# Keys of four attention heads: one masked VectorE operation in place of four ScalarE operations

## The diff under test

VectorE makes all four masked copies of the keys in one operation, (keys + bias) x mask, with the keys and the mask broadcast; it stands in VectorE's step behind the additions for V and ahead of the copy of att_T. The four ScalarE operations, and the bias by head that they used, are gone.

```diff
@@ scalar, attention_step
-                        act.wait_ge(k_bias_ready, 1)
+                        act.wait_ge(qk_bias_loaded, 16 * R * 2)
                     nc.scalar.activation(q_T[:], qkT[:, 0:P], ACT.Identity, bias=qk_bias[:, 0:1]).then_inc(q_ready, 1)
-                    for h in range(CLASS_HEADS):
-                        last = nc.scalar.activation(k_by_head[:, h, :], qkT[:, P:2 * P], ACT.Identity,
-                                                    bias=k_bias[:, h:h + 1], scale=head_mask[:, h:h + 1])
-                    last.then_inc(k_ready, 1)
@@ vector
-            def bias_by_head():
-                dve.wait_ge(qk_bias_loaded, 16 * R * 2)
-                nc.vector.tensor_scalar(k_bias[:], head_mask, qk_bias[:, 1:2], None, ALU.mult).then_inc(k_bias_ready, 1)
+            def keys_by_head(n):
+                dve.wait_ge(q_ready, n + 1)
+                if n == 0:
+                    dve.wait_ge(qk_bias_loaded, 16 * R * 2)
+                nc.vector.scalar_tensor_tensor(
+                    out=k_by_head[:], in0=qkT[:, P:2 * P].unsqueeze(1).to_broadcast([P, CLASS_HEADS, P]),
+                    scalar=qk_bias[:, 1:2], in1=head_mask.unsqueeze(2).to_broadcast([P, CLASS_HEADS, P]),
+                    op0=ALU.add, op1=ALU.mult).then_inc(k_ready, 1)
@@ vector, attention_step
                     last.then_inc(v_ready, 1)
+                    keys_by_head(n)
                 if 0 <= j - 1 < CHUNKS:
                     dve.wait_ge(att_T_done, j)
                     nc.vector.tensor_copy(att_T[:], bank[0][:, 0:P]).then_inc(att_T_copied, 1)
@@ vector, ahead of the attention steps
-            bias_by_head()
```

More of the change, by code:

```diff
@@ L234, in macaron_kernel @@
         qk_bias = sb("qk_bias", [P, 2])
-        k_bias = sb("k_bias", [P, CLASS_HEADS])
         gate_by_class = sb("gate_by_class", [P, R, E])
@@ L317, in macaron_kernel @@
         gate_rows_loaded, gate_ready = sem("gate_rows_loaded"), sem("gate_ready")
-        qk_bias_loaded, k_bias_ready = sem("qk_bias_loaded"), sem("k_bias_ready")
+        qk_bias_loaded = sem("qk_bias_loaded")
         att_T_done, att_T_copied = sem("att_T_done"), sem("att_T_copied")
```

## The computation

```python
q = (X @ Wq + bq).reshape(B, S, H, D)
kv = (X @ Wkv + bkv).reshape(B, S, 2, H, D)
...
scores = jnp.einsum('bsqhd,bskhd->bshqk', sq, sk) * scale
probs = jax.nn.softmax(scores, axis=-1)
ctx = jnp.einsum('bshqk,bskhd->bsqhd', probs, sv)
...
x = x + 0.5 * _L0_ffn_ref(_layernorm(x, axis=-1), ...)
x = x + _L0_attn_ref(_layernorm(x, axis=-1), ...)
x = x + 0.5 * _L0_ffn_ref(_layernorm(x, axis=-1), ...)
```

## The kernel as it stood

| | before |
|---|---|
| median of 3 runs | 460.88 us (459.87 to 462.05) |
| the profiled execution | 461.21 us, span 459.3 us |
| TensorE busy | 411.4 us (90%) |
| VectorE busy | 313.9 us (68%) |
| ScalarE busy | 335.0 us (73%) |
| GpSimd busy | 308.5 us (67%) |
| attention stage, 240 to 250 us: TensorE, VectorE, ScalarE busy | 8.08, 9.28, 7.78 us of 10 |
| mean granted TensorE clock | 0.962 |

### Its profile

One profiled execution on the slowest core, in us unless ns is written; L12 is line 12 of the kernel. 1 busy time (PEld: TensorE's weight loads), 2 busy tenths in 40 slices (PEclk: granted clock), 3 DMA queues, 4 the chain that ended last, 5 costly groups with the idle time before them and its releaser, 6 DMA issues.

```text
span 459.3 us, 13359 instructions
## 1 busy us (share of the span) xinstructions
PE 411.4 (90%) x3915; PEld 390.4 (85%) x3915; DVE 313.9 (68%) x1217; ACT 335.0 (73%) x976; POOL 308.5 (67%) x359
## 2 busy tenths in 40 slices
PE   4999799999999999979988887646999999999993
PEld 4999699999999999957777665536999999999993
DVE  3678578986666666648989999944858655555551
ACT  2222388878888888599998877423888888888871
POOL 2367777777777767584051887888777776777554
PEclk9999999999999999989999999566999999999998
DMA  7991424442443116630000111014342325311110
GB/s 213 339 349 54 130 62 130 116 137 80 112 115 99 56 49 190 174 97 1 2 4 1 44 32 51 30 51 122 106 121 85 105 85 147 109 53 42 38 34 13
DMA packets 54245, 43.39 MB, mean 94 GB/s; under 512 B 9853, under 2 KB 48002, under 8 KB 54176
## 3 DMA queue, kind: packets, MB, share of 16 engines
q1 hardware_dynamic: 44816, 24.41, 20.0%
q0 software_dynamic: 8640, 17.52, 11.2%
q10 hardware_dynamic: 720, 0.61, 0.5%
HBM read 23.82 MB, written 19.62 MB: 95 GB/s over the span
## 4 chain that ended last, share of the span: by engine, by line
PE 75%; POOL 10%; DVE 5%; issue 4%; DMA 2%; ACT 2%; SPq 1%; POOLq 0%; DVEq 0%; ACTq 0%
PE classes L1224 28%; PE bank L1213 19%; PE classes L1213 9%; POOL sorted_rows L556 6%; PE classes L1169 5%; PE bank L1159 4%; PE bank L1203 4%; PE bank L1261 2%; DMA x_sb<-in_x 1%; POOL x_sb L512 1%; DVE probs L1033 1%; DVE row_max L1031 1%; PE classes L1287 1%; PE bank L1331 1%; POOL x_sb L479 1%
## 5 line engine op out<-in xcount | busy, mean ns | idle before, releaser
L556 POOL DMA_INDIRECT sorted_rows<-x_sb,rows x128 | 125.0, 976 | 59.6 <-issue 23.0
L1224 PE MATMUL classes<-w_sb,hT 128*128 x1136 | 149.4, 275 | 0.0
L1224 PEld LDWEIGHTS classes<-w_sb,hT 128*128 128x128 f32 x1136 | 137.7, 192 | 0.0
L595 ACT ACTIVATE hT<-bank,stage_w 128x128 f32<-128x128 f32 x380 | 108.4, 368 | 30.8 <-PE bank L1213 30.2
L1213 PE MATMUL bank<-xT,stage_w 128*128 128x128 f32 x760 | 103.3, 280 | 0.5 <-DVE xT L950 0.3
L1213 PEld LDWEIGHTS bank<-xT,stage_w 128*128 128x128 f32 x760 | 95.1, 197 | 0.9 <-issue 0.9
L613 ACT ACTIVATE stage_w<-w_pack 128x516 f32 x142 | 91.4, 647 | 0.0
L564 POOL DMA_INDIRECT out_x<-y_rows,tile_rows x71 | 70.5, 993 | 30.3 <-DVE y_rows L964 12.8
L950 DVE COPY xT<-bank 128x128 f32<-128x128 f32 x142 | 41.1, 290 | 70.5 <-PE bank L1203 68.6
L564 POOL DMA_INDIRECT x<-y_rows,tile_rows x71 | 70.4, 992 | 25.6 <-issue 11.7
L595 ACT ACTIVATE hT<-classes,stage_w 128x128 f32<-128x128 f32 x188 | 53.6, 369 | 25.7 <-PE classes L1213 25.4
(11 more groups left out here) (132 smaller groups left out, 515.4 us busy)
## 6 DMA issues: line engine op xcount, KB each, us to landing
tile_rows<-sorted_rows SPq DMA_DIRECT2D x142, 68.0 KB
x_sb<-x SPq DMA_DIRECT2D x16, 268.0 KB, 5.3
x_sb<-in_x SPq DMA_DIRECT2D x16, 256.0 KB, 6.3
w_pack<-in_w SPq DMA_DIRECT2D x8, 256.0 KB
sorted_rows<-x_sb,rows POOLq DMA_INDIRECT x128
w_sb<-in_w SPq DMA_DIRECT2D x8, 256.0 KB, 6.5
sorted_rows<-filler SPq DMA_DIRECT2D x17, 68.0 KB
x<-y_rows,tile_rows POOLq DMA_INDIRECT x71
```

The source lines that it names most:

```text
L556: pool.indirect_dma_start(out=sorted_rows, out_offset=bass.IndirectOffsetOnAxis(ap=rows[k][:, t:t + 1], axis=0), in_=x_sb[:, groups[k][0] ...
L595: last = nc.scalar.activation(hT[:, n % HIDDEN, c, :], bank[n % HIDDEN][:, c * P:(c + 1) * P], ACT.Relu, bias=stage_w[:, n % WEIGHT_SLOTS, ...
L1224: last = nc.tensor.matmul(bank[4 + n % 2][:, 0:D], hT[:, n % HIDDEN, c, :], w2_sb[:, bass.ds(expert[i], 1), c, :], start=(c == 0), stop=(c ...
```

## On the chip

The edit cost 2.4% of the run time.

The changed kernel took 472.78 us (median of 4 runs, 469.33 to 473.92), the kernel before 461.47 us beside it: a ratio of 1.0241, 95% interval 1.0210 to 1.0272. It is slower by about 11 us. The forecast was 464.7 us, range 461.5 to 469.5.

The account below looks back on a forecast made before the run. The prediction took the attention loop between VectorE and TensorE as the bound. Turns +8.4, early slack -1.0, early saving -2.2 and end slack -1.4 gave net +3.8 us, so 464.7 us, range 461.5 to 469.5.

Parts of the forecast that it names:

- The limit and the direction: Attention stage: VectorE and TensorE drive each other in a loop, ScalarE is not waited for; slower by over 0.5%: 0.74.
- The sum of the turns: Attention loop ahead of the att_T copy: about 13 turns times 0.65 us, +8.4 us; slack in six early turns, -1.0 us.
- The early saving: First attention turns, ScalarE's keys on the chain: about two turns save some 1.1 us each, -2.2 us.
- The slack at the end: Last attended chunk: GpSimd, busy with its own scatters, takes it up late, which hides -1.4 us of delay.
- strongest way to the other side: End of attention: GpSimd's scatters set it and ScalarE's early saving reaches them, hiding the delay; 460 us, no own chance.
- The step that failed: the clock: TensorE: if less dense, it could drop its clock earlier; named for the high side, without size or chance.

## Review

### Why the prediction was right or wrong

**The main cause.** The kernel became slower because VectorE, already busy 90% of each attention turn, got a 0.75 us operation into the chain that every turn waits for. The turn grew from 5.53 to 6.19 us. With such an operation added alone, and ScalarE's work left as it was, the kernel took 8.1 us more (ratio 1.0176), most of the 11 us measured for the change. With the keys on VectorE but 0.69 us of other work taken away ahead of the copy, it took 460.63 us, as before the change (ratio 1.0004). On top of the longer turn, the profiled execution lost about 7 us to a fallen TensorE clock; how much of the median that is stays open (below).

**The limit and the direction: right.** The prediction named the loop between VectorE and TensorE, the place ahead of the copy of att_T (VectorE's copy that TensorE's next transposes of x wait for), and a slower kernel. It held that ScalarE is not what the loop waits for: with three of ScalarE's four key operations taken away from the second chunk on, the kernel took 461.49 us (ratio 1.0023). The trace after shows TensorE idle 0.65 us for just that copy in every plain turn, where it had gone on without a pause before.

**The sum of the turns, +8.4 - 1.0 = +7.4 us: right in sum, partly by luck.** The prediction took 13 turns at 0.65 us each, less 0.15 us of slack in six early ones. In the changed kernel with the clock held up by unused TensorE products, and in the kernel before with the extra operation alone, the 13 turns from the first to the fourteenth chunk took 88.66 and 88.56 us against 80.75 us before, so +7.8 to +7.9 us. Both parts were too small, and the errors cancel. The operation was taken as 0.65 us from the subtraction of the same 128x512 size (0.692 us) and measured 0.751 us, which is 9.8 us over 13 turns. The turns hid 1.9 us of it and not 1.0 us: only 0.09 us in each plain turn (0.75 less 0.66), and more elsewhere, as in the first turn, which grew by 0.19 us with the extra operation alone (5.59 against 5.40 us). The Trainium skill, in VectorE: DVE Perf Modes, The TRN2 errata, says that the fp32 two-tensor add takes (N+151)/0.96 ns; for 512 elements that is 691 ns, which agrees with the 692 ns of the subtraction, here with a source in PSUM. As an estimate for the keys' three-operand form it would be 60 ns short of the 751 ns measured.

**The early saving, -2.2 us: mis-sized.** The prediction took two early turns in which ScalarE's keys stand on the chain and gave each 1.1 us. The first attended chunk was done only 1.27 us earlier, and 0.83 us of that was there already at the first query product of the stage (193.90 us against 194.73 us), ahead of any keys. That leaves 0.44 us for the keys. With three of ScalarE's four operations taken away from the second chunk on, and nothing else changed, the first and second attended chunks came 0.09 and 0.10 us earlier. That an operation lies on the chain shows what was waited for, not how soon the next wait would have come.

**The slack at the end, -1.4 us: mis-sized.** The prediction read it at the last chunk, where VectorE was done 1.45 us before GpSimd took the chunk up. GpSimd takes the chunks in order, and one chunk earlier the slack was 0.7 us. After the change it is there, at chunk 14 counted from 0, that GpSimd waits 1.99 us for VectorE, and its four scatters behind it delay the last chunk. So the delay was not hidden behind the scatters, as the prediction's strongest way to the other side (460 us) had it. The sum without the clock, with the terms at their measured size, is -0.4 us for the keys in the early turns, +7.9 us for the turns and -0.7 us at the end, so +6.7 us, or 467 to 468 us; with the stage's earlier start counted in (-1.3 in place of -0.4), +5.9 us. Either is inside the range.

**The step that failed: the clock.** It stood in the prediction as a half sentence on the high side, with no term. In the profiled execution of the changed kernel the granted clock fell three times to the lower level, for some 14 us each, between 238 and 300 us; before, it first fell at 288 us but for a few us at 203 us. The eight turns from chunk 5 to chunk 13 took 65.35 us; with the same VectorE work and the clock held up by unused TensorE products they took 57.70 us, about 7.6 us less. That closes the account of the profiled pair: -1.3 at the start, +7.9 for the turns, +7.3 for the clock over all 13, -0.7 at the end, together 13.2 us, against 13.26 us measured at the first tile of the second feed-forward block. The order of events in the trace is this: a longer VectorE path leaves TensorE waiting; TensorE drops from 93% to 81% busy in a turn; the clock falls; and while it is down TensorE becomes the slower engine and sets the turn. That the waits made the clock fall is argued, and shown only in part. For it: with 0.69 us of other work taken off VectorE the turn was 5.62 us and no fall of 14 us came ahead of 287 us, while with turns of 5.85 us (keys behind the copy) and 5.93 us (half the keys on VectorE) such a fall came. Against it: with the extra operation alone TensorE was busy the same 5.04 of 6.19 us, and the clock stayed at 1.00 from 210 to 290 us. The Trainium skill, in TensorE: Matmul & The Clock Gate, What's actually happening, says that the gate follows how busy the engine has recently been; the direction of the changed kernel's rows (93% to 81% busy, then 0.50) agrees with it.

**What stays open.** How much of the median's 11 us is the clock. The account by turns leaves 4 to 5 us of it. Two readings pull apart. Among the four runs of the changed kernel the time goes with the mean clock: 473.92 us at 0.923, 472.86 and 472.70 us at 0.941, 469.33 us at 0.949. But the changed kernel with filled TensorE, whose clock was 0.956 to 0.966 in all runs, had a median of 470.62 us, only 2 us below, and the intervals of the two ratios overlap (1.0196 to 1.0245 and 1.0210 to 1.0272). In the profiled pair the clock's part is shown; over the runs its size is not.

### What to carry to other kernels

Before moving work between engines, compare their busy shares within one turn of the loop, not over the span: here VectorE stood at 68% of the span and 90% of the turn, and one more operation of 0.75 us made each plain turn 0.66 us longer. Take a saving from an engine on the chain only after looking for the wait that stands next behind it; relieving ScalarE of three quarters of its keys gave nothing. And where a change makes TensorE wait a little in each turn, its clock may cost a second time (some 7 us in the changed kernel's profiled execution, nothing from 210 to 290 us in that of the extra operation), so the range belongs wider on that side.

### What the runs showed of the hardware

- The same pattern of TensorE's work gave two outcomes, each seen in one profiled execution. With 5.04 us busy in turns of 6.19 us the clock stayed at 1.00 from 210 to 290 us in the kernel with the extra VectorE operation, and fell at 238 us, after four such turns, in the changed kernel. Even with turns of 5.85 and 5.93 us it fell. A busy share of a turn did not tell which it would be.
- A fall in the attention of the changed kernel lasted some 14 us each time, although TensorE was busy almost without a pause (13.35 us in each of the windows 238 to 252, 262 to 276 and 286 to 300 us).
- `scalar_tensor_tensor` with two broadcast operands and a PSUM source took 751 ns for 128x512 and 483 ns for 128x256: 268 ns for the second 256 columns, so an estimate from these two is about 215 ns an operation besides the columns. The subtraction of 128x512 from PSUM took 692 ns.
